# Gate rows spread over the partitions straight from SBUF, one transfer for each expert

### What does this kernel compute?

```python
def ffn(x, ...):                                  # x: 256 tokens x 128
    ...                                           # softmax attention, residual
    gates = softmax(x @ Wg + bg, axis=-1)         # 256 x 8
    hmid = relu(einsum('bsh,ehd->bsed', x, W1) + b1)     # 8 experts, 128 -> 512
    eout = einsum('bsed,edh->bseh', hmid, W2) + b2       # 512 -> 128
    y = einsum('bse,bseh->bsh', gates, eout)
    return x + y

x = x + 0.5 * ffn(layernorm(x), ...)              # phase 0
x = x + decayed_retrieval(layernorm(x), ...)
x = x + 0.5 * ffn(layernorm(x), ...)              # phase 1, the same weights
```

### Which lines change?

The buffer in memory, its store and the wait for it go. Eight transfers, one for each expert, read one row of `gT` (1 KB on one partition) 128 times each and write it to all 128 partitions, each with a semaphore of its own. VectorE waits for the semaphore of the expert that it is at, in place of one wait for each half.

```diff
-GATE_HALVES = 2
...
-        gT_ready, gT_done, gate_rows_out = sem("gT_ready"), sem("gT_done"), sem("gate_rows_out")
-        gbc_in = [sem(f"gbc_in{i}") for i in range(GATE_HALVES)]
+        gT_ready, gT_done = sem("gT_ready"), sem("gT_done")
+        gbc_in = [sem(f"gbc_in{e}") for e in range(NE)]
...
                 sp.wait_ge(gT_done, k + 1)
-                sp.dma_start(gate_rows[k], gT[:, :]).then_inc(gate_rows_out, 16)
-                sp.wait_ge(gate_rows_out, 16 * (k + 1))
-                for i in range(GATE_HALVES):
-                    es = slice(i * NE // GATE_HALVES, (i + 1) * NE // GATE_HALVES)
-                    sp.dma_start(gbc[:, es, :], gate_rows[k, es, :].partition_broadcast(P)).then_inc(gbc_in[i], 16)
+                for e in range(NE):
+                    sp.dma_start(gbc[:, e, :], gT[e:e + 1, :].unsqueeze(1).to_broadcast([1, P, SEQ])).then_inc(gbc_in[e], 16)
...
                 dve.wait_ge(down_ready, NPAIR * k + PPE * (e + 1))
-                if e % (NE // GATE_HALVES) == 0:
-                    dve.wait_ge(gbc_in[e * GATE_HALVES // NE], 16 * (k + 1))
+                dve.wait_ge(gbc_in[e], 16 * (k + 1))
...
                 dve.wait_ge(down_ready, NPAIR * (k + 1))
+                dve.wait_ge(gbc_in[e], 16 * (k + 1))
```

### Where does the old version spend its time?

The page is one execution under the profiler, slowest core; times in us unless marked ns, Lnnn a source line. Parts: engine busy times, 40 slices in busy tenths (PEclk is TensorE's granted clock), DMA queues, the critical chain, the costliest instruction groups (busy, mean ns, idle before and its releaser), DMA issues.

```text
span 79.7 us, 1590 instructions; the slowest of 8 cores (78.0 to 79.7 us)
## 1 busy us (share of the span) xinstructions
PE 74.2 (93%) x549; PEld 69.5 (87%) x549; DVE 53.1 (67%) x144; ACT 52.4 (66%) x131; POOL 27.1 (34%) x35
## 2 busy tenths in 40 slices
PE   4999999999999988998999699999999999999970
PEld 4998989869999978996999579899999999999950
DVE  1357736490598339999768547367857689999850
ACT  1435643999999999993042245529999998997000
POOL 1045000999999963599472300000000000000000
PEclk9999999999999999999999999999999999999999
DMA  1988999994044889400000000000004910000001
GB/s 11 255 173 195 259 296 306 321 356 185 6 156 154 278 234 279 164 0 0 0 0 0 0 0 0 0 8 0 0 4 146 349 39 0 0 0 0 4 0 66
DMA packets 2919, 8.46 MB, mean 106 GB/s; under 512 B 464, under 2 KB 864, under 8 KB 2912
## 3 DMA queue, kind: packets, MB, share of 16 engines
q1 hardware_dynamic: 2336, 7.23, 29.7%
q0 software_dynamic: 288, 1.05, 5.0%
q10 hardware_dynamic: 288, 0.09, 0.5%
HBM read 8.22 MB, written 0.15 MB: 105 GB/s over the span
## 4 chain that ended last, share of the span: by engine, by line
PE 41%; DMA 25%; DVE 9%; ACT 9%; issue 8%; SPq 2%; POOL 2%; POOLq 1%; DVEq 0%
DMA wraw<-experts 13%; DMA gbc<-gate_rows 10%; PE down_ps L420 6%; PE down_ps L416 5%; PE down_ps L417 5%; PE up_ps L367 5%; PE up_ps L373 4%; PE up_ps L368 4%; ACT whi L502 4%; ACT hF L545 4%; DVE down_ps L716 3%; PE down_ps L404 2%; DMA gate_rows<-gT 2%; DVE hlo L686 1%; PE up_ps L354 1%
## 5 line engine op out<-in xcount | busy, mean ns | idle before, releaser
L843 POOL TENSOR_TENSOR wlo<-wraw,whi 128x512 fp32r<-128x512 f32 (+1 forms) x16 | 19.8, 1274 | 9.4 <-ACT whi L502 7.5
L545 ACT ACTIVATE hF<-up_ps,pcol 128x256 f32<-128x256 f32 x42 | 17.3, 475 | 2.1 <-PE up_ps L354 1.9
L367 PE MATMUL up_ps<-zhi,wlo 128*128 128x256 f32 x54 | 16.1, 299 | 0.0
L416 PE MATMUL down_ps<-hhi,wlo 128*128 128x256 f32 x52 | 14.8, 285 | 0.6 <-DVE facc L729 0.6
L373 PE MATMUL up_ps<-zlo,whi 128*128 128x256 f32 x54 | 15.1, 280 | 0.0
L368 PE MATMUL up_ps<-zhi,whi 128*128 128x256 f32 x54 | 15.1, 279 | 0.0
L420 PE MATMUL down_ps<-hlo,whi 128*128 128x256 f32 x52 | 14.7, 283 | 0.3 <-DVE hlo L686 0.3
L417 PE MATMUL down_ps<-hhi,whi 128*128 128x256 f32 x52 | 14.6, 280 | 0.0
L686 DVE TENSOR_TENSOR hlo<-hF,hhi 128x512 fp32r<-128x512 f32 x15 | 10.3, 689 | 2.9 <-ACT hhi L552 2.5
L283 PE MATMUL up_ps<-zeros 128*128 128x256 f32 x55 | 10.6, 339 | 1.2 <-DVE zeros L779 1.2
L416 PEld LDWEIGHTS down_ps<-hhi,wlo 128*128 128x128 f32 x52 | 9.8, 188 | 0.8 <-DVE facc L729 0.8
(11 more groups left out here) (132 smaller groups left out, 116.5 us busy)
## 6 DMA issues: line engine op xcount, KB each, us to landing
wraw<-experts SPq DMA_DIRECT2D x8, 512.0 KB, 11.6
gbc<-gate_rows SPq DMA_DIRECT2D x4, 512.0 KB, 6.7
whi<-experts POOLq DMA_DIRECT2D x2, 512.0 KB, 6.3
shp<-decay_shapes SPq DMA_DIRECT2D x1, 384.0 KB, 9.4
wattn<-attn_weights SPq DMA_DIRECT2D x1, 260.0 KB, 3.4
xs<-x_rows SPq DMA_DIRECT2D x1, 128.0 KB, 2.6
out_rows<-xs SPq DMA_DIRECT2D x1, 128.0 KB, 1.7
ident_t<-identity ACTq DMA_DIRECT2D x1, 64.0 KB, 2.8
```

The lines of the kernel that those rows point to most:

```text
L367: pe.matmul(dst, w1lo[:, e, tile(d)], zhi[:, :], start=True, stop=False)
L416: pe.matmul(dst, w2lo[:, e, tile(d)], hhi[:, slot(k, p), cols], start=(d == 0), stop=False)
L545: act.activation(h, up, ACT.Relu, bias=pcol[:, COL_B1 + n:COL_B1 + n + 1]).then_inc(relu_done, 1)
L843: pool.tensor_tensor(wlo[:, e, n, cols], wraw[:, e, n, cols], whi[:, e, n, cols].bitcast(F32), ALU.subtract).then_inc((w1lo_done, w2lo_don ...
```

### How fast was the old version?

| | before |
|---|---|
| median of 2 runs | 81.36 us |
| the profiled execution's own time | 81.52 us |
| its span, slowest core | 79.7 us |
| spans of the 8 cores | 78.0 to 79.7 us |
| TensorE busy | 74.2 us (93%) |
| VectorE busy | 53.1 us (67%) |
| ScalarE busy | 52.4 us (66%) |
| GpSimd busy | 27.1 us (34%) |
| granted TensorE clock | 0.999 or 1.000 on six cores, 0.996 on two |
| share of the chain of waits: transfer into `gbc` | 10% |
| share of the chain of waits: store of `gate_rows` | 2% |
| idle time of VectorE that a transfer into `gbc` ended | 2.0 us, in one wait |

### Did it help?

Run time went up by 55.4%.

| | before | after |
|---|---|---|
| median | 81.85 us (10 runs) | 125.11 us (11 runs, 124.81 to 126.14) |
| ratio after/before | | 1.5535, 95% interval 1.5451 to 1.562 |
| profiled execution, own time | 81.52 us | 124.69 us |
| its span | 79.7 us | 122.9 us |
| TensorE busy | 74.2 us (93%) | 85.8 us (70%) |

The kernel became 1.55 times as slow; by the medians it takes 43.3 us more. The ratio compares fast runs alone: of the ten runs of the kernel before these are the three from 80.59 to 80.75 us, while the other seven took 81.84 to 82.07 us, so the two medians by themselves give 1.53. Both profiles are of the slowest of the eight cores.

A forecast was written before the change was run, and what follows sets the result against it. TensorE was taken to bound the kernel in both phases, with gate rows from single partitions now delaying it: 81.4 us plus 41.2 us for the later last row gives 122.6 us; predicted 122 us, range 100 to 138.

The forecast's parts named there:

- The main cause: Gate-row transfers in both phases: the source, SBUF rows each on one partition, was expected to decide; slower by over 2% 0.85.
- The price of one row: Each expert's 128 KB from one partition: one of sixteen equal paths, 437/16 = 27.3 GB/s, so 4.8 us.
- Phase 0: Eight rows one after the other: 19.68 + 1.4 + 38.4 = 59.5 us for the last, 20.1 us after the old fold began.
- Phase 1: Gates ready at 77.5 us, last row 39.8 us later at 117.3, where the fold began at 76.08: 41.2 us later in all.
- The clock: In the pauses of compute: a lowered clock might add 1 or 2 us.
- The other side: One partition feeds all engines at the common rate: VectorE's 2.0 us wait goes, 80.5 us; chance of within 2% 0.12.
- The case between: Gate-row transfers: rows 0 to 3 and 4 to 7 go over two paths at once, ending near 100 us; no chance of its own.

### Why was the prediction right?

**The main cause.** Each of the eight transfers reads one row of `gT`, which lies on one partition, 128 times. A partition and its neighbours deliver 25 to 27 GB/s to all DMA engines together, so the 128 KB of one expert take about 5 us and a phase's 1 MB nearly 40 us, where two transfers from memory needed 8.0 us in phase 0. VectorE waited 42.9 us for gate rows in the two phases, TensorE waited behind it, and the kernel went from 81.85 to 125.11 us. Three runs show it together. With only the source put back in memory the kernel took 81.92 us (80.67 before the change on that chip). With four source partitions it took 133.94 us when they were neighbours (0 to 3) and 82.96 us when they were 0, 4, 8 and 12, with the same packets and the same number of reads for each row.

**The price of one row.** The prediction estimated 27.3 GB/s and 4.8 us for an expert, taking the 437 GB/s at which the rate seemed to level off as sixteen equal paths. Measured are 26 to 27 GB/s and gatings mostly 5.0 us apart. That level was a weak support for it: in finer slices the rate of the kernel before goes above 437, up to 601. What carried the estimate was the assumption of sixteen equal and separate paths. No run counted the paths; but four neighbours gave no more than one partition, and four that lay four apart gave 88 to 99 GB/s. The Trainium skill, SBUF — State Buffer, section "Door 1: The DMA port swizzle (why `[64,N]` ≈ `[32,N]`)", states it as a rule: partitions 0 to 3 lie on one port, 4 to 7 on another, and each port is worth 27.2 GB/s. These runs agree, with 25 to 27 GB/s for partitions 0 to 3 and with a second path for 4 to 7.

**Phase 0.** Forecast: the last row 20.1 us later than the fold began before, at 59.5 us. Measured: the last expert is gated at 59.58 us, 20.2 us later than before:

```profile
39.41 0.61 DVE L741 SCALAR_TENSOR_TENSOR end_gated<-down_ps,pcol,gbc 128x128 f32<-128x128 f32 x2 [0.44 <-PE down_ps L404]
```

That the sum is right to 0.1 us is in part luck. It took all eight rows one after the other at 27.3 GB/s. With neighbours as the only sources, at 25 to 27 GB/s, eight transfers took 43.6 us from the first issue to the last gating; here it was 39.6. So a rate below the estimate and a short overlap of two paths that the prediction did not count seem to have offset each other; neither was tested alone. The overlap shows in the rate: in phase 1 it stands at 61 to 84 GB/s in three half-microsecond slices between 94 and 101 us, near the change from the rows of partitions 0 to 3 to those of 4 to 7.

**Phase 1.** Forecast: gates ready another 20.1 us later, the last row 41.2 us later in all. Measured: the first transfer is issued at 79.30 us, 21.9 us after the store of before (57.44), and the last expert is gated at 118.65 us, 42.5 us after that of before. The two gatings, before and after:

```profile
76.12 0.61 DVE L741 SCALAR_TENSOR_TENSOR end_gated<-down_ps,pcol,gbc 128x128 f32<-128x128 f32 x2 [0.55 <-PE down_ps L404]
```

```profile
118.65 0.61 DVE L737 SCALAR_TENSOR_TENSOR end_gated<-down_ps,pcol,gbc 128x128 f32<-128x128 f32 x2 [1.73 <-DMA gbc<-gT]
```

So the step between the phases was 1.8 us too small, and the rows of phase 1 took 0.4 us less than forecast (39.4 for 39.8). The step was too small because the prediction left out what stands in the queue behind the gate rows: the load of the decay shapes. It landed at 60.43 us, and the chain of waits of the changed kernel goes through it:

```profile
48.04 12.39 DMA shp<-decay_shapes
60.43 0.02 issue
60.46 0.62 ACT dpow L582
61.08 0.07 issue
61.15 1.00 POOL dmask L866
62.15 0.82 POOL total L869 x2
```

GpSimd began `total` 2.6 us behind the last gating, where it had been 0.4 us before, and the retrieval waits for that.

**The clock.** The prediction allowed 1 or 2 us for a lowered clock. The granted clock was 0.50 (1.2 of 2.4 GHz) from about 41 to 64 us, after TensorE had begun to pause between gate rows at 29 us, again from 98.5 to 115 us, and after 119 us. From the last gating to the end the kernel took 4.2 us, where it had been 3.6 us. That makes at most 0.7 us of the difference. Behind the rows of phase 0 the low clock cost nothing that shows: from GpSimd's `total` to the first gate transfer of phase 1 it took 17.2 us, 17.6 before. The rest of it fell where TensorE waited anyway. The sum: 42.5 + 0.7 = 43.2 us, which is what the two profiled executions differ by in span and in time. The forecast was 122.6 us with 122 named, 125.11 measured.

**The other side.** The prediction said that with fast gate rows TensorE would win about 1 us, for 80.5 us. No run bore that out, though the outcome did not hang on it. With the eight transfers reading from memory the rows came early, VectorE's 2.0 us wait went, and the last experts of phase 0 were gated 1.5 us sooner; still that kernel took 81.92 us and was 1.7% slower than before (interval 1.1 to 2.4%). With all 128 partitions as the source and no wait for gate rows either, one run took 81.61 us, where runs of the kernel before ranged from 80.13 to 81.87 us. There was also less to win than the 2.0 us: in the profile before only the slowest core waited that long for gate rows, one other waited 0.9 us, and six did not wait at all. In the profile of the kernel with the rows from memory, the transfers by which GpSimd loads the first two experts' weights landed 3.0 us later and GpSimd reached `total` 1.8 us later, so that the wait moved to another engine. Its clock was lowered for a few microseconds (0.50 from 44 to 46 us). The run with four partitions that lay four apart had `total` later still, at 41.2 to 42.1 us on all cores where it was 38.1 to 39.8 before, and took 82.96 us. That the later weights make up the whole of the 1.7% was not tested alone.

**The case between.** It was said that two paths at once would end near 100 us. That was not what the change does, as its queue asks for one path four times in a row; with the order 0, 4, 1, 5, 2, 6, 3, 7 it was 101.5 us.

### What carries over to other kernels?

Ask of a broadcasting transfer not only how many partitions it writes but how many it reads: a row on one partition of SBUF went out at 26 to 27 GB/s to all sixteen DMA engines together, and a detour of 1.4 us through memory was worth 43 us here. If such a transfer must be, put the source rows four partitions apart and let neighbours in the queue read from different groups (tried here within partitions 0 to 15 only). A queue with long issue times, or engines that are 80% busy at a tenth of the usual rate, is the symptom of a blocked path and not its cause.

### What did the runs show of the hardware?

- Four source partitions side by side (0 to 3) delivered 25 to 27 GB/s together, four that lay four apart (0, 4, 8, 12) 88 to 99 GB/s.
- The order of transfers in one queue decides whether two paths work at once: 27 GB/s with the experts in order, 54.5 GB/s with the groups in turn, from 4 us after the start of the traffic on (42 over the time of the first seven rows).
- SyncE's issue of a transfer took 0.4 us while the transfers drained fast (eight in 3.8 us) and up to 8.3 us while they did not (eight in 28 us).
- From all 128 partitions to all 128, in 1 KB packets within SBUF, 128 KB went in bursts of 360 to 410 GB/s.
